# Projections and experts by plain 32-bit products, the expert bias by a row of ones

## What was changed

The weights `w`, `za`, `wo`, `ew_up` and `ew_down` and the activations `xh`, `yT` and `hid` are single tensors of type `float32`, and each projection and expert product is one matmul per block of 128 rows instead of three. The steps that split operands are gone. The projection weights are loaded in four parts of 4, 6, 8 and 16 tiles straight to their place, the experts' weights at the start, into tensors of their own. The bias of the second layer is one row, and a product of a row of ones with it opens each sum of `p_dn`; GpSimd's work on it is gone. In the experts VectorE's steps of a pass are put into another order.

```diff
 # projections
-                    r = split3(p_proj[m % 2][:], w_hi[:, k, cols], w_lo[:, k, cols], xh_hi[:, k], xh_lo[:, k], k, k == KT - 1)
+                    r = nc.tensor.matmul(p_proj[m % 2][:], w[:, k, cols], xh[:, k], start=(k == 0), stop=(k == KT - 1))
...
-                    r = split3(t[:, 0:ZA], xh_hi[:, k, cols], xh_lo[:, k, cols], za_hi[:, k], za_lo[:, k], k, k == KT - 1)
+                    r = nc.tensor.matmul(t[:, 0:ZA], xh[:, k, cols], za[:, k], start=(k == 0), stop=(k == KT - 1))
...
-                        r = split3(t[:, j * DM:(j + 1) * DM], yT_hi[:, cols], yT_lo[:, cols],
-                                   wo_hi[:, k], wo_lo[:, k], k, k == KT - 1)
+                        r = nc.tensor.matmul(t[:, j * DM:(j + 1) * DM], yT[:, cols], wo[:, k], start=(k == 0), stop=(k == KT - 1))
 # loads
+PARTS = (0, 4, 10, 18, TILES)
-            load_quarter(0)
-            load_quarter(1)
+            load_tiles(0)
...
+            load_tiles(1)
+            sp_.dma_start(y_sum[:, 0:KT, :], w_out.rearrange("(k p) n -> p k n", p=P)).then_inc(s_wo, 16)
+            load_tiles(2)
+            load_tiles(3)
+            sp_.dma_start(ew_up[:], w_up.rearrange("e (k p) n -> p (e k) n", p=P)).then_inc(s_experts, 16)
+            sp_.dma_start(ew_down[:], w_down.rearrange("e (f p) n -> p (e f) n", p=P)).then_inc(s_experts, 16)
 # VectorE, activations of a projection
-            def split_job(t, hi, lo, count):
-                nc.vector.tensor_copy(hi, t[:]).then_inc(s_tc, 1)
-                dve.wait_ge(s_tc, count)
-                nc.vector.tensor_tensor(lo, t[:], hi.bitcast(F32), ALU.subtract).then_inc(s_tdone["dve"], 1)
...
+                    nc.vector.tensor_copy(xh[:, k], t[:]).then_inc(s_tdone["dve"], 1)
 # start: VectorE
-            weights_lo(0)
             take_norm(None)
-            weights_lo(1)
-            split_small()
-            weights_lo(2)
-            weights_lo(3)
+            order_steps()
 # experts: TensorE
-                    r = split3(p_up[m % 2][:], up_hi[:, e * KT + k, cols], up_lo[:, e * KT + k, cols],
-                               xh_hi[:, k], xh_lo[:, k], k == 0, k == KT - 1)
+                    r = nc.tensor.matmul(p_up[m % 2][:], ew_up[:, e * KT + k, cols], xh[:, k], start=(k == 0), stop=(k == KT - 1))
...
+                    dst = p_dn[h][e][:, c * DM:(c + 1) * DM]
+                    nc.tensor.matmul(dst, ones[:], bd[:, e], start=True, stop=False)
                     for f in range(FT):
-                        r = split3(p_dn[h][e][:, c * DM:(c + 1) * DM], h_hi[:, e * FT + f, cols],
-                                   h_lo[:, e * FT + f, cols], dn_hi[:, e * FT + f], dn_lo[:, e * FT + f],
-                                   f == 0, f == FT - 1)
+                        r = nc.tensor.matmul(dst, hid[:, e * FT + f, cols], ew_down[:, e * FT + f], start=False, stop=(f == FT - 1))
 # experts: ScalarE
-                nc.scalar.activation(hid[:, m % 2], p_up[m % 2][:], ACT.Gelu if m < FT else ACT.Relu,
-                                     bias=bu[:, m:m + 1]).then_inc(f_act, 1)
...
-                nc.scalar.activation(h_hi[:, m], hid[:, m % 2], ACT.Copy).then_inc(f_hhi, 1)
+                nc.scalar.activation(hid[:, m], p_up[m % 2][:], ACT.Gelu if m < FT else ACT.Relu,
+                                     bias=bu[:, m:m + 1]).then_inc(f_act, 1)
 # experts: GpSimd
-                    pool.tensor_scalar(bias0[:, c], bd[:, 0], first_wins[:, c:c + 1], None, ALU.mult).then_inc(f_sel, 1)
-                    pool.tensor_scalar(bias1[:, c], bd[:, 1], second_wins[:, c:c + 1], None, ALU.mult).then_inc(f_sel, 1)
...
-                    pool.tensor_tensor(y1[:, half].rearrange("p a b -> p (a b)"), y1[:, half].rearrange("p a b -> p (a b)"),
-                                       bias0[:, half].rearrange("p a b -> p (a b)"), ALU.add).then_inc(f_y1b, 1)
 # experts: VectorE
-                nc.vector.tensor_tensor(h_lo[:, m], hid[:, m % 2], h_hi[:, m].bitcast(F32), ALU.subtract).then_inc(f_hlo, 1)
...
+                    combine(i - 1, 0)
+                    combine(i - 1, 1)
+                    out_stats(i - 1)
+                    out_variance(i - 1)
+                if not is_last(i):
+                    norm_stats(i + 1)
+                    norm_variance(i + 1)
+                gate(i)
+                if not is_first(i):
+                    norm_out(i - 1)
```

More of the change, by code:

```diff
@@ L178, in sem @@
             return ctx.enter_context(nc.semaphore(name))
-        za_hi, za_lo = sb("za_hi", [P, KT, ZA], F32R), sb("za_lo", [P, KT, ZA], F32R)
-        wo_hi, wo_lo = sb("wo_hi", [P, KT, DM], F32R), sb("wo_lo", [P, KT, DM], F32R)
+        za, wo = sb("za", [P, KT, ZA]), sb("wo", [P, KT, DM])
         bc = sb("bc", [P, 2 * QT, TOK])
@@ L194, in mamba_block @@
         yg, o_sb = y_sum, u_norm
-        yT_hi, yT_lo = sb("yT_hi", [P, KT * 2 * P], F32R), sb("yT_lo", [P, KT * 2 * P], F32R)
+        yT = sb("yT", [P, KT * 2 * P])
         NL = 2 * QUAD
@@ L231, in mamba_block @@
         s_mats, s_const, s_wo = sem("s_mats"), sem("s_const"), sem("s_wo")
-        s_wld = [sem(f"s_wld{c}") for c in range(4)]
-        s_whi, s_scaled = sem("s_whi"), sem("s_scaled")
-        s_wsplit, s_small = sem("s_wsplit"), sem("s_small")
+        s_wld = {m: sem(f"s_wld{m}") for m in PARTS[:-1]}
+        s_za, s_small = sem("s_za"), sem("s_small")
         s_init, s_pick = sem("s_init"), sem("s_pick")
@@ L256, in mamba_block @@
         s_xn2, s_held = sem("s_xn2"), sem("s_held")
-        s_experts, s_ehi = [sem("s_experts_up"), sem("s_experts_dn")], sem("s_ehi")
+        s_experts = sem("s_experts")
         s_first = sem("s_first")
@@ L360, in tile_of @@
             return n % (2 * QT)
[L364 to L380, removed]
         block = ctx.enter_context(nc.Block())
@@ L387, in _, with load_tiles @@
             w_src = w_tiles.rearrange("(k p) n -> p k n", p=P)
-            def load_quarter(c):
-                k, cols = quarter(c)
-                sp_.dma_start(stage(c), w_src[:, k, cols]).then_inc(s_wld[c], 16)
+            def load_tiles(k):
+                cols = slice(PARTS[k] * P, PARTS[k + 1] * P)
+                sp_.dma_start(w[:, :, cols], w_src[:, :, cols]).then_inc(s_wld[PARTS[k]], 16)
             sp_.dma_start(u_in[:], of_pass(u_p, 0)).then_inc(s_u, 16)
             sp_.dma_start(mats_sb[:], mats[:, 0:3 * P]).then_inc(s_mats, 16)
-            load_quarter(0)
-            load_quarter(1)
+            load_tiles(0)
             sp_.dma_start(cw[:], conv_w).then_inc(s_const, 16)
             sp_.dma_start(cb[:], conv_b).then_inc(s_const, 16)
-            sp_.dma_start(z_silu[:, 0:3, :].rearrange("p a b -> p (a b)")[:, 0:KT * ZA],
-                          w_za.rearrange("(k p) n -> p k n", p=P)).then_inc(s_wo, 16)
+            za_src = w_za.rearrange("(k p) n -> p k n", p=P)
+            sp_.dma_start(za[:, :, 0:DM], za_src[:, :, 0:DM]).then_inc(s_za, 16)
+            sp_.dma_start(a_abs[:, 0:KT], za_src[:, :, DM:ZA]).then_inc(s_za, 16)
             sp_.dma_start(zb[:], z_bias.rearrange("(o n) -> o n", o=1).broadcast_to([P, DM])).then_inc(s_const, 16)
@@ L471, in _ @@
                 one_pass(i)
[L474 to L477, removed]
+            sp_.wait_ge(s_experts, 32)
             sp_.wait_ge(s_ln, PAIRS * 13 + 13)
@@ L487, in _ @@
         def _(pe):
[L488 to L492, removed]
             def open_job(name, i):
@@ L509, in project @@
                     pe.wait_ge(s_tap0, i * TILES + m - 1)
-                if i == 0 and m in (0, TILES // 2):
-                    pe.wait_ge(s_wsplit, 4 if m else 2)
+                if i == 0 and m in s_wld:
+                    pe.wait_ge(s_wld[m], 16)
                 for k in range(KT):
@@ L521, in project_za @@
                 if i == 0 and c == 0:
-                    pe.wait_ge(s_small, 4)
+                    pe.wait_ge(s_za, 32)
+                    pe.wait_ge(s_small, KT)
                 for k in range(KT):
                     cols = slice(c * P, (c + 1) * P)
-                    r = split3(t[:, 0:ZA], xh_hi[:, k, cols], xh_lo[:, k, cols], za_hi[:, k], za_lo[:, k], k, k == KT - 1)
+                    r = nc.tensor.matmul(t[:, 0:ZA], xh[:, k, cols], za[:, k], start=(k == 0), stop=(k == KT - 1))
                 r.then_inc(s_tfull, 1)
@@ L685, in project_out @@
                 wait_taken(pe, f"YT{h}-", body)
-                pe.wait_ge(s_small, 5)
+                pe.wait_ge(s_small, 2 * KT)
                 for j in range(2):
@@ L806, in silu_z @@
                 wait_taken(act, "ZA3", i)
-                if i == 0:
-                    act.wait_ge(s_small, 4)
-                else:
+                if i != 0:
                     act.wait_ge(s_sq, i * 4)
@@ L912, in one_pass @@
                         squares(i - 1)
[L914 to L917, removed]
             for i in range(PAIRS):
@@ L927, in _ @@
                     decays(*head)
[L928 to L934, removed]
             squares(PAIRS - 1)
@@ L1056, in _ @@
```

(145 more changed lines are left out.)

37 lines of the change are left out of this document (4 added, 33 removed).

## What the kernel has to compute

```python
def attn(u, W_in, z_bias, conv_w, conv_b, D, rms_w, W_out):   # u: 16 x 256 x 256
    proj = jnp.einsum('bld,ed->ble', u, W_in)                 # 4352 + 256 + 32 columns
    xBC, z, A_log = jnp.split(proj, [CONV_DIM, CONV_DIM + D_INNER], axis=-1)
    xp = jnp.pad(xBC, ((0, 0), (3, 0), (0, 0)))
    xBC = silu(conv_b + sum(xp[:, w:w + L, :] * conv_w[:, w] for w in range(4)))
    ...                                                       # Y = ssd(X, A, B, C) + D * X
    yn = rmsnorm(y * silu(z + z_bias)) * rms_w
    return jnp.einsum('ble,de->bld', yn, W_out)

def ffn(x, Wg, W0a, b0a, W0b, b0b, W1a, b1a, W1b, b1b):
    top = jnp.argmax(softmax(x @ Wg.T), axis=-1)
    out0 = gelu(x @ W0a.T + b0a) @ W0b.T + b0b
    out1 = relu(x @ W1a.T + b1a) @ W1b.T + b1b
    return where(top == 0, out0, out1)

x = x + layernorm(attn(layernorm(x), ...))
x = x + layernorm(ffn(layernorm(x), ...))
```

## Baseline

| what | value |
|---|---|
| median of 3 runs | 1415.49 us (1415.41 to 1416.42) |
| the profiled execution's own time | 1416.54 us |
| its span | 1414.8 us |
| mean granted TensorE clock | 0.94 of full |
| TensorE busy | 1186.7 us (84%) |
| VectorE busy | 1039.0 us (73%) |
| ScalarE busy | 779.3 us (55%) |
| GpSimd busy | 483.1 us (34%) |
| VectorE idle before taps (L1189), ended by ScalarE's first tap (L789) | 189.0 us |
| TensorE idle before projections (L491), ended by VectorE's taps (L1189) | 34.2 us |
| TensorE busy in 0 to 45 us (first loads, splitting of weights) | 18.96 us |
| TensorE busy in 1130 to 1210 us (between the blocks) | 48.45 us |

### Profiler output for the unedited kernel

The page is one execution under the profiler, slowest core; times in us unless marked ns, Lnnn a source line. Parts: engine busy times, 40 slices in busy tenths (PEclk is TensorE's granted clock), DMA queues, the critical chain, the costliest instruction groups (busy, mean ns, idle before and its releaser), DMA issues. The chain is left out here.

```text
span 1414.8 us, 26508 instructions
## 1 busy us (share of the span) xinstructions
PE 1186.7 (84%) x10328; PEld 912.0 (64%) x10328; DVE 1039.0 (73%) x1927; ACT 779.3 (55%) x1158; POOL 483.1 (34%) x553
## 2 busy tenths in 40 slices
PE   2789879978987898799879987998799865999995
PEld 2566656656665666567656665676567544999995
DVE  6778868867886788678867887788778853657754
ACT  3475466655665565556556655665566642445452
POOL 2033113512251225122512151316031612675775
PEclk8899999998999899999999998999899976999998
DMA  7000000100010001000100010001000021121211
GB/s 213 8 2 3 16 8 17 32 1 8 17 32 1 9 17 32 1 8 17 32 1 8 17 32 1 8 17 32 1 8 16 17 90 55 41 65 45 81 40 45
DMA packets 33707, 38.65 MB, mean 27 GB/s; under 512 B 2708, under 2 KB 32180, under 8 KB 33072
## 3 DMA queue, kind: packets, MB, share of 16 engines
q1 hardware_dynamic: 33152, 35.92, 8.3%
q0 software_dynamic: 432, 1.05, 0.4%
HBM read 28.83 MB, written 9.18 MB: 27 GB/s over the span
## 5 line engine op out<-in xcount | busy, mean ns | idle before, releaser
L1189 DVE SCALAR_TENSOR_TENSOR bc<-p_proj,cw,bc 128x510 f32<-128x510 f32 (+2 forms) x768 | 561.4, 739 | 194.6 <-ACT bc L789 189.0
L957 POOL TENSOR_SCALAR_AFFINE_SELECT decay<-decay 128x512 f32<-128x512 f32 x256 | 163.0, 637 | 804.5 <-ACT decay L827 804.3
L789 ACT ACTIVATE bc<-p_proj,cb,cw 128x512 f32<-128x512 f32 x256 | 199.0, 777 | 361.1 <-PE p_proj L491 360.5
L491 PE MATMUL p_proj<-xh_hi,w_hi 128*128 128x512 f32 x544 | 248.7, 457 | 55.7 <-DVE bc L1189 34.2
L491 PE MATMUL p_proj<-xh_hi,w_lo 128*128 128x512 f32 x544 | 221.1, 406 | 0.0
L491 PE MATMUL p_proj<-xh_lo,w_hi 128*128 128x512 f32 x544 | 220.9, 406 | 0.0
L1195 DVE TENSOR_TENSOR decay<-p_g,decay 128x512 f32<-128x512 f32 x256 | 174.1, 681 | 34.2 <-PE p_g L595 33.8
L491 PEld LDWEIGHTS p_proj<-xh_hi,w_hi 128*128 128x128 f32 x544 | 106.9, 197 | 112.1 <-DVE bc L1189 49.1
L827 ACT ACTIVATE decay<-p_d 128x512 f32<-128x512 f32 x256 | 152.1, 594 | 37.6 <-PE p_d L581 37.2
L595 PE MATMUL p_g<-bc 64*128 64x128 f32 x2048 | 155.8, 290 | 16.9 <-DVE decay L1195 16.6
L595 PEld LDWEIGHTS p_g<-bc 64*128 64x128 f32 x2048 | 132.0, 194 | 54.3 <-issue 48.4
(11 more groups left out here) (160 smaller groups left out, 2004.4 us busy)
## 6 DMA issues: line engine op xcount, KB each, us to landing
x_in<-u SPq DMA_DIRECT2D x9, 512.0 KB, 3.9
bc<-w_tiles SPq DMA_DIRECT2D x4, 1088.0 KB, 11.5
z_raw<-u SPq DMA_DIRECT2D x8, 512.0 KB, 4.1
x_dram<-u_norm SPq DMA_DIRECT2D x8, 512.0 KB, 3.0
x_in<-x_dram SPq DMA_DIRECT2D x8, 512.0 KB, 3.9
x_res<-x_dram SPq DMA_DIRECT2D x8, 512.0 KB, 4.7
out<-y SPq DMA_DIRECT2D x8, 512.0 KB, 3.0
d_mov<-cs_dram SPq DMA_DIRECT2D x64, 12.0 KB
```

Of the source, the lines that this page charges most:

```text
L491: r = nc.tensor.matmul(out, x, y, start=(k == 0 and m == 0), stop=(last and m == 2))
L789: nc.scalar.activation(dst, p_proj[m % 2][:], ACT.Identity, bias=cb[:, m:m + 1], scale=cw[:, m, TAPS - 1:TAPS]).then_inc(s_tap3, 1)
L957: pool.affine_select(out=v, in_=v, compare_op=ALU.is_ge, fill=0.0, base=0, pattern=[[0, NBC], [1, P]], channel_multiplier=-1).then_inc(s_m ...
L1189: nc.vector.scalar_tensor_tensor(out=d3[:, :, shift:], in0=src[:, :, :SEQ - shift], scalar=cw[:, m, w:w + 1], in1=d3[:, :, shift:], op0=AL ...
```

## A guess before measuring

The prediction took TensorE to bound the kernel in both changed stages. 1415 + 75 (state-space) + 68 (experts) - 20 (weight splitting gone) = 1538 us, with 1495 to 1575 us in 8 cases of 10 and slower at 0.94.

## Measured

Slower: a run takes 7.0% more time than it did.

The changed kernel takes 1516.32 us (median, 1512.08 to 1516.97) against 1415.94 us before: a ratio of 1.0703, 95% interval 1.0683 to 1.0723. It is slower by 100 us.

The account below looks back on a forecast made before the run.

Parts of the forecast that it names:

- price of a plain product: TensorE: a plain 32-bit product of 512 columns takes 0.88 us in the experts, where three split products take 0.69.
- ratio of 1.3: TensorE: plain product's time against three split ones, taken as 1.3 and not 1.42 because the 1.82 us hold some start-up.
- 1 for the gate: Experts, per pass: the gate has fewer instructions, -1 us.
- bias products: Experts, per pass: the eight bias products add 3.5 us on TensorE.
- experts' term: Experts: longer products, eight bias products and a shorter gate, about +8.5 us a pass, +68 over eight passes.
- 13 us of projections: State-space stage, per pass: 34 tiles of two products, 0.19 us more each, give 13 us.
- 1.5 us of other products: State-space stage, per pass: the products for z and for the output add 1.5 us.
- lost a third in waits: State-space stage, per pass: a third of the products' added time is lost in waits on VectorE.
- shorter copies: State-space stage: the shorter copies at the end of a pass give 1 us back.
- work taken from ScalarE, VectorE and GpSimd in the experts: Experts: these three engines lose work but are not the limit; no time was counted for it.
- Both ends: Start and before the experts: weight splitting goes; TensorE idles some 57 us there, 20 us counted back.
- state-space term: State-space stage: longer products less waits and shorter copies, about +9 us a pass, +75 over eight passes.

## Afterwards

### Why the prediction came near, and which terms were off

Forecast: 1538 us, slower. Measured: 1516.32 us against 1415.94, slower by 100 us. The direction was right, and so was the mechanism: TensorE pays for plain products, and for the products of a row of ones, in a stage where it is the limit. But the forecast put the larger part into the state-space passes (75 us, against 68 in the experts), and it lay in the experts. That the number came as near as 22 us is in part luck, since a term that was 43 us too large met two that were 19 us too favourable.

The main cause is TensorE's work in the experts, where TensorE is busy without a gap: that stage went from 226.3 to 308.7 us, 82 of the 99 us between the two profiled executions. Two runs split it. With the bias given back to GpSimd and all plain products kept, the kernel took 1462.36 us and this stage 257.7 us, so the products of a row of ones cost 51 us in it. With nothing changed but the products, the kernel took 1506.48 us and this stage 257.5 us, so plain products in place of three split ones cost the other 31 us. The state-space passes add 32 us, and 15 us come back at the start and between the blocks.

- **The price of a plain product was right.** It was taken as 0.88 us for 512 columns, where three split ones take 0.69, from sums of 128 columns. (The ratio of 1.3 that the forecast names gives 0.90.) In the experts after, four products of 512 columns take 3.43 us, 0.86 us each. With the products alone changed, a pass of the experts grew by 4.2 us; the forecast had 6 less 1 for the gate. The Trainium skill ("FP8 and Floating Point Precision", TensorE Precision Notes) says that true FP32 takes four passes through the array; the trace agrees: two instructions of 0.43 us for each product, against 0.23 us for one split product of 512 columns, 3.7 times as much.
- **The bias products were mis-sized.** The forecast charged 3.5 us a pass for the eight, as for any plain product of 256 columns. They cost 6.57 us. With 128 equal rows in place of the one row the kernel took 1492.01 us and the eight cost about 3.5 us, so the price per column was right; the one row itself cost 3.1 us a pass. Its weight load, and that of the 128-row product behind it, did not run under the product before. The experts' term was +68 us and measured +82.
- **The state-space stage was mis-sized the other way.** The forecast put 13 us of projections and 1.5 us of other products into a pass, lost a third in waits, took 1 us for shorter copies, and came to +9 a pass and +75 in all (its own steps give 8.7 and 69). In the last four spacings the pass grew from 139.96 to 143.3 us, +3.4. With the products alone changed it grew to 146.75: the products show 6.8 of their 14.5 us, about half and not two thirds. A part of the miss is TensorE's clock, which the sum leaves out. In the second spacing of the kernel after the granted clock was 0.95, as it was before, and the pass took 146.20 us, +6.2; from the fourth on it was 0.98 and the pass took 143.3 us. The second and the fifth spacing differ in three places alone, by 2.9 us together, where the lower level, 1.2 GHz, was granted in the slower pass only or for longer. Why the clock stayed up in the later passes was not tried. Of the 34 spacings of ScalarE's first taps in one pass, 17 grew by 0.3 us or more from the kernel before to the kernel after, and nine moved by less than 0.05 us; that fits a wait for another engine that ends later than the longer product. Seven shrank, most by 1.24 us, where the granted clock was 0.79 before and 1.00 after, and by 0.97 us at the hand-over to the next pass. With one product in place of three in the kernel before, a pass fell by 10.3 of 31 us removed, with the granted clock at 0.85; so there, too, not all of TensorE's time showed.
- **The shorter copies were worth about what was counted.** Against the products alone the other edits give 3.4 us a pass back, where the forecast had 1. Of this 1.4 us stand at the hand-over to the next pass in each of the last four spacings, where two copies replace four operations between the transposes and the first tap (2.90 for 4.02 us). The rest lies where the granted clock differed: up to 1.1 us in a projection early in the pass, which ran at the lower level for longer with the splitting, and 1.5 to 1.6 us in another place in three of the four. That the splitting causes this is not shown.
- **The work taken from ScalarE, VectorE and GpSimd in the experts was worth nothing, as forecast.** With it kept, a pass of plain products takes 30.21 us; with ScalarE's and VectorE's part of it taken out and their steps reordered, 30.21 us. GpSimd's part was kept in both, and TensorE had no gap there.
- **Both ends gave 15 us, not 20.** The start gave 11.9 us, the stretch between the blocks 3.3 us. Against the products alone, the two stretches are 14.6 and 7.8 us shorter; a part of that pays for the longer products in them. What the loads gave and what the splitting gave was not separated.

The forecast lay 22 us high (24 us by the spans of the profiled executions) because the state-space term was 43 us too large (75 for 32), while the experts' term was 14 us and the ends' term 5 us too favourable. This split is rough: the seven spacings hold seven of the eight state-space passes, and the growth of the eighth lies in the two ends.

### What to carry to other kernels

Price a product by the engine's instructions for its type: here three `float32r` products of 512 columns were cheaper (0.69 us) than one plain 32-bit product (0.86 us), though they look like three times the work. Before moving side work onto an engine, look whether that engine has a gap in the stage: GpSimd added the bias for nothing, and TensorE, busy without a gap, paid 51 us for it. An operation that serves as a small extra among large ones can cost more than its own row shows: here a product of one row among products of 128 rows also cost its neighbour the overlap of its weight load, and 128 equal rows took 24 us less. And where a stage runs at two levels of the clock, compare passes at the same granted clock before a difference is put down to an edit.

### What the runs showed of the hardware

A product of one row between products of 128 rows cost 0.82 us, one of 128 rows and the same 256 columns 0.43 us, although its weight load is no longer: 182 ns a load for one row and 190 ns for 128 rows, in stretches of 165 us of the two kernels. The Trainium skill ("TensorE: Matmul & The Clock Gate", LDWEIGHTS) says that the load's time goes by columns and not by rows; the trace agrees, and shows that what the row count changed is when the load starts: with its own product in place of 0.21 us ahead.

The granted clock of TensorE in the state-space stage was 0.85 with one product in a projection, 0.95 with three split ones and 0.98 with the longer plain ones (500 to 920 us of each kernel). The work alone does not settle it: in the kernel with the plain products the same pass was granted 0.95 in the second spacing and 0.98 from the fourth on, and took 146.20 and 143.3 us. So 2.9 us of a pass went with the clock alone, nearly as much as the whole change added to one of the last passes (3.4 us).
